# A two-layer transformer step with routed experts: zero fills and scatters in short queues, the second half's moved beside the first half's blocks

## The diff under test

The second half's 19 fills leave the stretch before the attention: one is issued after every second one of the blocks 0 to 36. A fill waits until the fill two before it has landed, and a scatter until the scatter four before it has landed; the semaphores go round rings of 2 and 4. The second half's scatters wait for its fills and thus go beside the first half's blocks. The last three parts of the gate and up weights (6, 7 and 6 experts) are loaded behind the first rows and down weights, at block 4 and at block 10, instead of ahead of the first rows.

```diff
--- before.py
+++ after.py
@@ -45,6 +45,7 @@
 FILL_ROWS = 5
 FILLS = SLOTS // (P * FILL_ROWS)
 SCATTERS = HT * TOPK0
+FILL_DEPTH, SCATTER_DEPTH = 2, 4
 
 
 W_EARLY = 13
@@ -273,8 +274,8 @@
         shared_in = sem("shared_in")
         w0_in = sem("w0_in")
         w_in = [sem(f"w_in{c}") for c in range(len(W_CHUNKS))]
-        fill_in = [sem(f"fill_in{h}") for h in range(2)]
-        scat_in = [sem(f"scat_in{h}") for h in range(2)]
+        fill_in = [sem(f"fill_in{s}") for s in range(FILL_DEPTH)]
+        scat_in = [sem(f"scat_in{s}") for s in range(SCATTER_DEPTH)]
         xb_in = [sem(f"xb_in{s}") for s in range(XB_RING)]
         wd_in = [sem(f"wd_in{s}") for s in range(WD_RING)]
         y_st = [sem(f"y_st{s}") for s in range(YB_RING)]
@@ -402,9 +403,9 @@
         def blk(c):
             return slice(c * BLK, (c + 1) * BLK)
 
-        def stores_before(n, s):
-
-            return len(range(s, n, YB_RING))
+        def of_ring(n, s, size):
+
+            return len(range(s, n, size))
 
         def whole(ap):
             return ap.rearrange("p a n -> p (a n)")
@@ -415,10 +416,14 @@
                 sp.dma_start(acc[:, 4 * c:4 * c + 4, :], x_nat[blk(c), :].rearrange("(j p) d -> p j d", p=P))\
                     .then_inc(x_in[c], 16)
 
-            def fill(h):
+            def fill(h, first, last):
                 rows_ = xg[h].rearrange("(n p r) d -> n p (r d)", p=P, r=FILL_ROWS)
-                for n in range(FILLS):
-                    sp.dma_start(rows_[n], zeros[:]).then_inc(fill_in[h], 16)
+                for n in range(FILLS * h + first, FILLS * h + last):
+
+                    s = n % FILL_DEPTH
+                    if n >= FILL_DEPTH:
+                        sp.wait_ge(fill_in[s], 16 * (n // FILL_DEPTH))
+                    sp.dma_start(rows_[n - FILLS * h], zeros[:]).then_inc(fill_in[s], 16)
 
             def experts_in(c):
                 first, last = W_CHUNKS[c]
@@ -434,22 +439,20 @@
             tokens_in(3)
             sp.dma_start(shd[:], sh_dn).then_inc(shared_in, 16)
             sp.wait_ge(zeros_made, 1)
-            fill(0)
+            fill(0, 0, FILLS)
             sp.dma_start(w0[:], w_attn).then_inc(w0_in, 16)
             experts_in(0)
-            fill(1)
 
 
             sp.wait_ge(attn_added, NT)
             sp.wait_ge(wk_done, 2)
             sp.wait_ge(table_done, 2)
-            for c in range(1, len(W_CHUNKS)):
-                experts_in(c)
 
             def block_rows(g):
                 h, b = divmod(g, NB)
                 if b == 0:
-                    sp.wait_ge(scat_in[h], 16 * SCATTERS)
+                    for s in range(SCATTER_DEPTH):
+                        sp.wait_ge(scat_in[s], 16 * of_ring(SCATTERS * (h + 1), s, SCATTER_DEPTH))
                 if needed(g - XB_RING + 1):
                     sp.wait_ge(x_tp, g - XB_RING + 1)
                 sp.dma_start(xb[:, g % XB_RING, :], xg[h][b * P:(b + 1) * P, :]).then_inc(xb_in[g % XB_RING], 16)
@@ -476,6 +479,7 @@
                 block_rows(g)
             for g in range(2):
                 down_weights(g)
+            experts_in(1)
             for g in range(ALL_BLOCKS):
                 if g >= 1:
                     block_out(g - 1)
@@ -483,6 +487,10 @@
                     down_weights(g + 2)
                 if g + 4 < ALL_BLOCKS:
                     block_rows(g + 4)
+                if g % 2 == 0 and g // 2 < FILLS:
+                    fill(1, g // 2, g // 2 + 1)
+                if g in (4, 10):
+                    experts_in(2 + (4, 10).index(g))
                 if g == SPLIT1_AT - 4:
 
                     sp.wait_ge(gu_mm, NB + 64)
@@ -525,15 +533,20 @@
 
             for h in range(2):
                 pool.wait_ge(slots_done, h + 1)
-                pool.wait_ge(fill_in[h], 16 * FILLS)
+                for s in range(FILL_DEPTH):
+                    pool.wait_ge(fill_in[s], 16 * of_ring(FILLS * (h + 1), s, FILL_DEPTH))
                 for t in range(HT * h, HT * h + HT):
                     for k in range(TOPK0):
+                        n = TOPK0 * t + k
+                        s = n % SCATTER_DEPTH
+                        if n >= SCATTER_DEPTH:
+                            pool.wait_ge(scat_in[s], 16 * (n // SCATTER_DEPTH))
                         pool.indirect_dma_start(xg[h], bass.IndirectOffsetOnAxis(ap=slot_idx[:, t, k:k + 1], axis=0),
-                                                tok[:, t, :], None).then_inc(scat_in[h], 16)
+                                                tok[:, t, :], None).then_inc(scat_in[s], 16)
 
             def outputs_in(h):
                 for s in range(YB_RING):
-                    pool.wait_ge(y_st[s], 16 * stores_before(NB * (h + 1), s))
+                    pool.wait_ge(y_st[s], 16 * of_ring(NB * (h + 1), s, YB_RING))
                 for i in range(SCATTERS):
                     n = SCATTERS * h + i
                     t, k = HT * h + i // TOPK0, i % TOPK0
```

## What the kernel has to compute

```python
def _L0_ffn_ref(hidden_states, router_weight, e_bias, Wg, Wu, Wd, sWg, sWu, sWd):
    x = hidden_states.reshape(-1, orig[-1])
    combine = _route(x, router_weight, e_bias)     # (tokens, 32), eight weights in a row
    def body(acc, ws):
        wg, wu, wd, cw = ws
        h = jax.nn.silu(x @ wg.T) * (x @ wu.T)
        return (acc + cw[:, None] * (h @ wd.T), None)
    acc, _ = jax.lax.scan(body, jnp.zeros_like(x), (Wg, Wu, Wd, combine.T))
    shared = jax.nn.silu(x @ sWg.T) * (x @ sWu.T) @ sWd.T
    return (acc + shared).reshape(orig)
# ...
xn = _layernorm(x, axis=-1)
x = x + _L0_attn_ref(xn, ...) + _L0_ffn_ref(xn, ...)
```

## Baseline

| what | number |
|---|---|
| median of 3 runs | 1309.3 us |
| profiled execution, its own time | 1306.03 us |
| its span | 1304.2 us |
| mean granted TensorE clock | 0.907 |
| TensorE matmul busy | 1061.8 us, 81% |
| VectorE busy | 538.0 us, 41% |
| ScalarE busy | 384.1 us, 29% |
| GpSimd busy | 316.5 us, 24% |
| DMA moved | 174.37 MB, mean 134 GB/s |
| share of the chain that ended last: TensorE | 66% |
| ... another core or an unknown queue | 12% |
| ... issue | 9% |
| ... DMA | 4% |

### Profiler output for the unedited kernel

One profiled execution on the slowest core, in us unless ns is written; L12 is line 12 of the kernel. 1 busy time (PEld: TensorE's weight loads), 2 busy tenths in 40 slices (PEclk: granted clock), 3 DMA queues, 4 the chain that ended last, 5 costly groups with the idle time before them and its releaser, 6 DMA issues.

```text
span 1304.2 us, 17206 instructions
## 1 busy us (share of the span) xinstructions
PE 1061.8 (81%) x4648; PEld 757.6 (58%) x4648; DVE 538.0 (41%) x1355; ACT 384.1 (29%) x963; POOL 316.5 (24%) x327
## 2 busy tenths in 40 slices
PE   5927220778559999999999999997569998999995
PEld 4714110445437667667666666765346776888773
DVE  6512100376313233223344444245568558444443
ACT  2200000111123333333333334342124433444521
POOL 3267777100000000000233331205566110000112
PEclk9867655889769999999999999798789999999999
DMA  9992222000165555555677776354332101001001
GB/s 369 420 384 107 96 97 96 17 1 1 66 234 178 173 174 178 176 168 177 197 219 222 226 223 208 90 160 136 98 105 70 35 29 32 31 26 38 25 17 49
DMA packets 100189, 174.37 MB, mean 134 GB/s; under 512 B 13782, under 2 KB 64946, under 8 KB 99458
## 3 DMA queue, kind: packets, MB, share of 16 engines
q1 hardware_dynamic: 87810, 139.69, 32.5%
q0 software_dynamic: 12288, 33.57, 8.2%
HBM read 104.52 MB, written 68.68 MB: 133 GB/s over the span
## 4 chain that ended last, share of the span: by engine, by line
PE 66%; another core or an unknown queue 12%; issue 9%; DMA 4%; DVE 4%; ACT 2%; POOL 1%; SPq 1%; POOLq 0%; DVEq 0%; ACTq 0%
PE banks L812 17%; PE banks L833 12%; PE banks L860 6%; PE banks L862 5%; PE banks L861 5%; PE banks L796 3%; DMA xb<-xg 3%; PE banks L823 3%; PE banks L733 2%; PE banks L1028 1%; PE banks L786 1%; PE banks L667 1%; PE banks L692 1%; PE banks L741 1%
## 5 line engine op out<-in xcount | busy, mean ns | idle before, releaser
L812 PE MATMUL banks<-wgu,xt 128*128 x760 | 299.1, 476 | 1.7 <-ACT xt L1180 1.0
L542 POOL DMA_INDIRECT yk<-yg,slot_idx x128 | 124.0, 969 | 590.2 <-DMA yg<-yb 442.5
L833 PE MATMUL banks<-wd,ht 88*128 88x256 f32 x760 | 198.8, 384 | 5.1 <-DVE ht L1609 3.7
L1609 DVE COPY ht<-banks 88x256 f32<-88x256 f32 x190 | 79.9, 421 | 215.8 <-PE banks L823 206.7
L531 POOL DMA_INDIRECT xg<-tok,slot_idx x128 | 125.1, 977 | 82.1 <-issue 51.1
L833 PEld LDWEIGHTS banks<-wd,ht 88*128 88x128 f32 x760 | 130.8, 192 | 17.3 <-DVE ht L1609 5.0
L812 PEld LDWEIGHTS banks<-wgu,xt 128*128 128x128 f32 x760 | 120.0, 193 | 35.6 <-issue 25.4
L1187 ACT ACTIVATE sg<-banks 128x176 f32<-128x176 f32 x190 | 60.3, 318 | 212.3 <-PE banks L812 178.3
L692 PE MATMUL banks<-shd,sh_t 128*128 128x256 f32 x96 | 31.0, 470 | 108.7 <-issue 89.1
L1616 DVE TENSOR_TENSOR hid<-sg,banks 128x176 f32<-128x176 f32 x190 | 64.1, 338 | 124.9 <-ACT sg L1187 122.8
L860 PE MATMUL banks<-xn_hi,w_gu_hi 128*128 128x512 f32 x224 | 101.9, 455 | 0.0
(11 more groups left out here) (254 smaller groups left out, 1492.7 us busy)
## 6 DMA issues: line engine op xcount, KB each, us to landing
wd<-in_wdn SPq DMA_DIRECT2D x190, 176.0 KB
xg<-zeros SPq DMA_DIRECT2D x38, 640.0 KB, 17.9
xb<-xg SPq DMA_DIRECT2D x190, 128.0 KB
yg<-yb SPq DMA_DIRECT2D x190, 128.0 KB
w_raw<-in_moe SPq DMA_DIRECT2D x28, 384.0 KB
wgu<-in_wgu SPq DMA_DIRECT2D x1, 4576.0 KB
wgu<-in_wgu SPq DMA_DIRECT2D x2, 2112.0 KB, 12.7
wgu<-in_wgu SPq DMA_DIRECT2D x1, 2464.0 KB, 13.3
```

The lines of the kernel that those rows point to most:

```text
L542: pool.indirect_dma_start(yk[:, n % YK_RING, :], None, yg[h], bass.IndirectOffsetOnAxis(ap=slot_idx[:, t, k:k + 1], axis=0))\
L812: mm = pe.matmul(bank[2 + g % 2][:, 0:2 * F0], xt[:, g % 2, k, :], wgu[:, bass.ds(expert[0], 1), k, :].rearrange("p a n -> p (a n)"), star ...
L833: mm = pe.matmul(bank[7][:, 0:D], ht[:, g % 2, c, :], wd[:, g % WD_RING, c, :], start=c == 0, stop=c == 1, skip_group_check=True)
L1609: v.tensor_copy(ht[:, g % 2].rearrange("p c n -> p (c n)"), bank[6][0:FH, 0:D])\
```

## On the chip

The kernel now needs 0.95% more time.

| | before | after |
|---|---|---|
| median | 1312.9 us (10 runs) | 1324.84 us (1318.41 to 1331.27, 10 runs) |
| ratio after / before | | 1.0095, 95% interval 1.0069 to 1.0121 |
| profiled execution, its own time | 1306.03 us | 1321.29 us |
| its span | 1304.2 us | 1319.5 us |
| first transpose of a block's rows, in the span | 371.4 us | 287.4 us |

What follows compares the result with a forecast made beforehand. Before the expert blocks the kernel was taken to be bound by waits that no engine's work explains. 1309 - 90 - 15 + 10 = 1214 us, taken as 1200 for uncounted short waits; 8 chances in 10 for 1145 to 1265.

Steps and rivals of the forecast that it cites:

- 90 us gained from the waits ahead of the blocks: Between 69 and 223 us: four unexplained waits of 117.6 us shrink without long queues and half the scatters, gain 90 us.
- 15 us from earlier first rows: Ahead of the first blocks: with expert weights no longer in front, the 17.85 us wait for xb shrinks by about 15.
- 10 us lost beside the blocks: Beside the blocks: fills, scatters and 6.8 MB of weights cut in ahead of rows and down weights, 10 us lost.
- a quarter of the waits: Ahead of the blocks: a quarter of the 117.6 us stays lost while the first half's 64 scatters run.
- The rival: Beside the blocks: sending scatters, not queue depth, holds signals up; 88 us stall, about 1325 us; slower by over 0.5%: 0.07.

## Review

### Why the prediction was wrong

**The step that failed: where the scatters' waits go.** The prediction forecast 1200 us (1145 to 1265): 90 us gained from the waits ahead of the blocks, 15 us from earlier first rows, 10 us lost beside the blocks. The kernel took 1324.84 us, 0.95% more than before. The term that failed is the 10 us: beside the blocks 96.9 us were lost (605.8 us from the first rows to the last, 508.9 before). The prediction saw that the waits lay where scatters were sent, and still took the long queues for their main cause. For the second half's scatters beside the blocks it counted nothing but their share of the DMA traffic, although it left a quarter of the waits to the first half's.

**Main cause: GpSimd's back-to-back sending of indirect scatters makes TensorE and the engines that wait for its results stand still, and the change moved half of it from beside the shared expert to beside the blocks.** In the 90 us of the second half's 64 scatters TensorE was busy for 23.75 us and did 6 blocks where 35 fit, about 75 us lost by the pace before. With those scatters left out TensorE was busy for 89.96 of the same 90 us, and the kernel took 1242.63 us. With the same scatters sent one each 2.1 us instead of each 1.275 us it was busy for 85.96 us, and the kernel took 1253.82 us, 0.9578 of the kernel before (0.9535 to 0.9621).

**Why the short queues didn't help.** The prediction gave them a share in the 90 us, with a quarter left. In the changed kernel the wait for the fourth scatter before never held GpSimd (0.30 us between the sends of a half but for one gap of 0.82 us, 0.97 us for each), so it sent as fast as before; with the short queues alone and nothing moved the kernel took 1306.27 us, 0.995 of before (0.9919 to 0.9981). The unexplained waits ahead of the attention shrank because half the scatters left: eleven pieces with 160.8 us in sum before, five with 75.1 us after. The first half's 64 scatters kept theirs. With those 64 sent as plain stores of the same size by SyncE instead, one each 0.62 us, TensorE was busy for all of the 40 us of the stores at 243 GB/s, where it had been busy for 22.03 us at 132 GB/s, and the kernel took 1250.13 us in one run: it is the sending by GpSimd, not the amount of traffic.

**The gain of the move, 90 us forecast.** The blocks began 84.0 us sooner: 15.9 us from the first rows' wait (17.85 us before, 1.94 after; 15 were forecast, right) and 68 us from the waits, so the 90 us were 22 us too many. The waits shrank by 85.8 us, but from their end to the wait for the first rows it now takes 138.3 us instead of 114.5, since less of the shared expert is done when they end.

**Fills, weights and rows in one queue, 10 us forecast.** The first 131 us of blocks held 41 blocks instead of 51, before any scatter of the second half was sent: 26 us. Two waits for rows of 9.11 and 7.99 us stood behind weight loads of 2.5 and 2.1 MB; with the weights ahead of the first rows again the longest such wait was 4.83 us, a wait of 17.37 us for the first rows was back, and the time did not change (1328.22 us, 1.0109 of before, 1.0074 to 1.0144). With the fills ahead of the attention again the kernel took 1307.54 us (0.9962 of before, 0.9923 to 1.0001). So the collisions are there, at more than twice the size. Most of the missing ten blocks stays unassigned: in the same 131 us the kernel held 44 with the weights ahead of the first rows and 42 with the fills ahead of the attention.

**The rival had it.** The prediction's way to slower was that the sending itself holds signals up, with 88 us lost and 1325 us in all; "slower by over 0.5%" got 7 chances in 100. Its mechanism is the one that the runs show, but its hit on the time is in part luck: the stall was about 75 us and not 88, the four-deep wait stretched nothing, and it gave the collisions no size. The trace of before held evidence for it that was passed over: the waits began 10 us after the first scatter and ended 7 us after the last one (sends up to 233 us, shared expert running again at 240 us), long after the fills had landed: from about 99 us on DMA was at a share below 0.3. And 37 gathers sent one each 2.7 us, between 700 and 800 us, left TensorE 99.45 of 100 us busy, while gathers sent one each 1.25 us behind the blocks, in runs between 895 and 941 us, went with unexplained waits of 13.07 and 11.17 us: what differs between the two is the gap, not the queue.

### What to carry to other kernels

An unexplained wait that lies exactly over another engine's run of instructions moves with that run; before moving the run to a stretch where the critical engine is full, space it out or test its parts, and price the move by what the waits cost where it stands. A limit on transfers under way paces nothing if each lands before the limit is reached: look at the gaps between the sends. If indirect transfers of GpSimd have to run beside TensorE work, leave a gap of about their own length between them: one each 2.1 us cost 3 blocks of 35 here, one each 1.275 us cost 29.

### What the runs showed of the hardware

While GpSimd sent indirect transfers each 1.275 us (0.97 us of sending and 0.30 us between), TensorE's completion signals reached VectorE and ScalarE 12, 17 and 21 us late, in order, at 1.2 to 1.4 us for each TensorE instruction, while ScalarE's signals to VectorE and TensorE took 0.03 and 0.14 us. The delay set in 5 to 10 us after the first send of a run. With the scatters one each 2.1 us it was nearly gone (TensorE busy for 85.96 of 90 us), with gathers one each 2.7 us wholly (99.45 of 100 us). Runs of gathers one each 1.25 us went with the same waits (13.07 and 11.17 us). Stores of the same 128 KB sent by SyncE, one each 0.62 us at 243 GB/s, held TensorE up not at all (40.00 of 40 us busy). Why only what TensorE has finished is heard of late, and what holds it, no run here shows. Each execution here was recorded by the profiler, so a part of its records in the delay isn't excluded either.
